# Patch and text embedding moved from a block of its own into the steps of the layers' pipeline, and the layer norm's x made on ACT

## The diff under test

The embedding block is gone. The patches are cut in 9 blocks of 128, and each block, like the text of each group of four samples, is a set of steps in iterations -4 to 3 of the linear layer's lists: `GA` gathers four samples' coefficients (POOL), `TS`/`TE` do their softmax (DVE, ACT), `ET`/`EX` transpose and mix the text (PE, ACT); `ES`, `EW`, `EP`, `EA`, `EV`, `EZ` are the patch statistics, their power, the projection, its eviction with the first norm folded in, the second power and the second norm. A block's tokens go from SBUF straight into `hid` by DMA. The host hands the patches in two layouts, plain for the statistics and turned for the matmul, with the weights already turned, so neither is transposed on PE. `LNX` goes from POOL to ACT, as one activation per sample. In the mixture layer `M` writes its maxima as a high and a low part with two further DVE operations. Weights are split into high and low parts between iterations.

```diff
+def blocks_of(g):
+
+    return (0, 1) if g == 0 else (g + 1,)
+
...
+ITERATIONS = range(-4, 2 * NG + 1)
+LINEAR_ONLY = ("EP", "ES", "EA", "EZ", "EW", "EV", "PB", "ET", "EX", "TS", "TE", "GA")
+MIXTURE_ONLY = ("HB", "G", "XV", "M", "MT", "MX", "KM", "OV")
...
 LINEAR_ORDER = dict(
     pe=(
         ("AV", 0, 0), ("S", 0, 1), ("QK", 1, 0), ("TN", 0, 0), ("OUT", -1, 3), ("QK", 1, 1), ("TC", 0, 0),
         ("AV", 0, 1), ("S", 0, 2), ("QK", 1, 2), ("TN", 0, 1), ("OUT", 0, 0), ("QK", 1, 3), ("TC", 0, 1),
-        ("AV", 0, 2), ("S", 0, 3), ("V", 1, 0), ("TN", 0, 2), ("OUT", 0, 1), ("XT", 2), ("TC", 0, 2),
-        ("AV", 0, 3), ("S", 1, 0), ("V", 1, 1), ("TN", 0, 3), ("OUT", 0, 2), ("TC", 0, 3),
+        ("AV", 0, 2), ("S", 0, 3), ("V", 1, 0), ("TN", 0, 2), ("OUT", 0, 1), ("XT", 2), ("ET", 4), ("TC", 0, 2),
+        ("AV", 0, 3), ("S", 1, 0), ("V", 1, 1), ("TN", 0, 3), ("EP", 4), ("OUT", 0, 2), ("EX", 4, 0),
+        ("EX", 4, 1), ("TC", 0, 3),
     ),
     act=(
-        ("AV", 0, 0), ("QK", 1, 0), ("QK", 1, 1), ("TC", 0, 0),
-        ("AV", 0, 1), ("QK", 1, 2), ("QK", 1, 3), ("TC", 0, 1),
-        ("AV", 0, 2), ("V", 1, 0), ("XT", 2), ("TC", 0, 2),
-        ("AV", 0, 3), ("V", 1, 1), ("TC", 0, 3),
+        ("TE", 4), ("AV", 0, 0), ("QK", 1, 0), ("QK", 1, 1), ("TC", 0, 0),
+        ("AV", 0, 1), ("QK", 1, 2), ("LNX", 2), ("QK", 1, 3), ("TC", 0, 1),
+        ("AV", 0, 2), ("V", 1, 0), ("XT", 2), ("ET", 4), ("TC", 0, 2),
+        ("AV", 0, 3), ("V", 1, 1), ("EX", 4, 0), ("EX", 4, 1), ("TC", 0, 3),
     ),
     dve=(
-        ("SX", 0, 1), ("TN", 0, 0), ("OUT", -1, 3), ("QK", 1, 0), ("QK", 1, 1),
-        ("SX", 0, 2), ("TN", 0, 1), ("OUT", 0, 0), ("QK", 1, 2), ("QK", 1, 3),
+        ("TS", 4, 0), ("SX", 0, 1), ("TN", 0, 0), ("OUT", -1, 3), ("QK", 1, 0), ("QK", 1, 1), ("TS", 4, 1),
+        ("SX", 0, 2), ("TN", 0, 1), ("OUT", 0, 0), ("QK", 1, 2), ("QK", 1, 3), ("ES", 4),
         ("SX", 0, 3), ("TN", 0, 2), ("OUT", 0, 1), ("XT", 2),
-        ("SX", 1, 0), ("TN", 0, 3), ("OUT", 0, 2), ("LN", 3),
+        ("SX", 1, 0), ("TN", 0, 3), ("OUT", 0, 2), ("LN", 3), ("EA", 4), ("EZ", 4),
     ),
     pool=(
-        ("QM", 1, 0), ("QM", 1, 1), ("LN", 3), ("LNX", 3),
+        ("GA", 4), ("QM", 1, 0), ("QM", 1, 1), ("EW", 4), ("LN", 3), ("EV", 4),
     ),
-    sp=(),
 )
...
+                def EP(g):
+                    for blk in blocks_of(g):
+                        ps = next_a(("EP", g, blk), yt_ready, blk, 0)
+                        pe.wait_ge(x_loaded[blk % RING], 16 * (blk // RING + 1))
+                        if blk == 0:
+                            pe.wait_ge(wg_ready, PCH)
+                        x = xin[blk % RING][:, 0:PD].rearrange("p (c r) -> p c r", c=PCH)
+                        accumulate(ps[:, 0:D], *((x[:, kc], wg[:, kc]) for kc in range(PCH))
+                                   ).then_inc(ep_filled.sem, 1)
+
+                def ET(g):
+                    ps = next_a(("ET", g, 0), coefT_ready, g, 0)
+                    cp_ready.wait(pe, g, 1)
+                    for s in range(G):
+                        mm = nc.tensor.transpose(ps[0:3 * NC, s * TXT:(s + 1) * TXT],
+                                                 cparts[g % 2][:, s].rearrange("p a n -> p (a n)"),
+                                                 ident[0:TXT, 0:TXT])
+                    mm.then_inc(et_filled.sem, 1)
+
+                def EX(g, n):
+                    ps = next_a(("EX", g, n, 0), text_ready, g, n)
+                    if n == 0:
+                        coefT_ready.wait(pe, g, 0)
+                    if g == 0:
+                        pe.wait_ge(prep, 7)
+                    for i in range(2):
+                        s = 2 * n + i
+                        mm = nc.tensor.matmul(ps[0:TXT, i * D:(i + 1) * D], coefT[g % 2][:, s * TXT:(s + 1) * TXT],
+                                              bases[:], start=True, stop=True)
+                    mm.then_inc(ex_filled.sem, 1)
...
+                def LNX(g):
+                    xt_filled.wait(act, g - 1, KC - 1)
+                    ln_rstd.wait(act, g, 1)
+                    for s in range(G):
+                        nc.scalar.activation(xn[:, s], hid[:, sample(g, s)], ACT.Identity, bias=shiftn[:, s:s + 1],
+                                             scale=rstd[:, s:s + 1]).then_inc(xn_ready.sem, 1)
+
+                def TE(g):
+                    ts.wait(act, g, 1)
+                    at = gath[:, G * g:G * g + G]
+                    nc.scalar.activation(at, at, ACT.Exp).then_inc(te.sem, 1)
...
+                    if not is_mixture(g):
+                        for blk in blocks_of(g):
+                            dve.wait_ge(z_landed[blk % 2], landed(blk))
+                        if g == 0:
+                            dve.wait_ge(cls_landed, 16)
+                        text_ready.wait(dve, g, 1)
...
-                        nc.vector.tensor_reduce(mrow[s % 2][:, 2 * p:2 * p + 2, 0:SLOTS], pair(p), AX.X, ALU.max
+                        nc.vector.tensor_reduce(mtop[s % 2][:, 2 * p:2 * p + 2], pair(p), AX.X, ALU.max
                                                 ).then_inc(max_done.sem, 1)
+                    max_done.wait(dve, g, 2 * s + 1)
+                    high = mrow[s % 2][:, :, 0:SLOTS]
+                    nc.vector.tensor_copy(high.bitcast(F32R), mtop[s % 2][:]).then_inc(mpart.sem, 1)
+                    mpart.wait(dve, g, 2 * s)
+                    nc.vector.tensor_tensor(mrow[s % 2][:, :, SLOTS:2 * SLOTS], mtop[s % 2][:], high, ALU.subtract
+                                            ).then_inc(mpart.sem, 1)
 
...
+                def TS(g, n):
+                    at = gath[:, G * g:G * g + G]
+                    wide = [TXT, G, NB]
+                    if n == 0:
+                        dve.wait_ge(gathered[g % 2], 16 * G * (g // 2 + 1))
+                        nc.vector.tensor_reduce(cmax[:], at, AX.X, ALU.max).then_inc(ts.sem, 1)
+                        ts.wait(dve, g, 0)
+                        nc.vector.tensor_tensor(at, at, cmax[:].unsqueeze(2).broadcast_to(wide), ALU.subtract
+                                                ).then_inc(ts.sem, 1)
+                        return
+                    te.wait(dve, g, 0)
+                    nc.vector.tensor_reduce(csum[:], at, AX.X, ALU.add).then_inc(ts.sem, 1)
+                    ts.wait(dve, g, 2)
+                    nc.vector.reciprocal(crec[:], csum[:]).then_inc(ts.sem, 1)
+                    ts.wait(dve, g, 3)
+                    et_filled.wait(dve, g - 2, 0)
+                    nc.vector.tensor_tensor(coef[:, :, 0:NB], at, crec[:].unsqueeze(2).broadcast_to(wide), ALU.mult
+                                            ).then_inc(ts.sem, 1)
+                    ts.wait(dve, g, 4)
+                    high = cparts[g % 2][:, :, 0:3:2]
+                    nc.vector.tensor_copy(high.bitcast(F32R), coef[:].unsqueeze(2).broadcast_to([TXT, G, 2, NC])
+                                          ).then_inc(ts.sem, 1)
+                    ts.wait(dve, g, 5)
+                    nc.vector.tensor_tensor(cparts[g % 2][:, :, 1], coef[:], cparts[g % 2][:, :, 0], ALU.subtract
+                                            ).then_inc(cp_ready.sem, 2)
+
+                def ES(g):
+                    for blk in blocks_of(g):
+                        dve.wait_ge(x_loaded[blk % RING], 16 * (blk // RING + 1))
+                        x = xin[blk % RING][:, PD:2 * PD]
+                        for n in range(2):
+                            nc.vector.bn_stats(pstat[:, blk, n], x[:, n * (PD // 2):(n + 1) * (PD // 2)]
+                                               ).then_inc(p_stats.sem, 1)
+                        p_stats.wait(dve, blk, 1)
+                        nc.vector.bn_aggr(pmv[:, blk], pstat[:, blk].rearrange("p a s -> p (a s)")
+                                          ).then_inc(p_aggr.sem, 1)
+                        p_aggr.wait(dve, blk, 0)
+                        nc.vector.tensor_scalar(pve[:, blk:blk + 1], pmv[:, blk, 1:2], LN_EPS, None, ALU.add
+                                                ).then_inc(p_var.sem, 1)
+                        nc.vector.tensor_scalar(pneg[:, blk:blk + 1], pmv[:, blk, 0:1], -1.0, None, ALU.mult
+                                                ).then_inc(p_var.sem, 1)
+
+                def EA(g):
+                    for blk in blocks_of(g):
+                        zb = z[blk % 2]
+                        ep_filled.wait(dve, blk, 0)
+                        p_var.wait(dve, blk, 1)
+                        if blk == 0:
+                            dve.wait_ge(wsum_ready, 3)
+                        nc.vector.scalar_tensor_tensor(yt[:], wsum[:], pneg[:, blk:blk + 1],
+                                                       ring("EP", g, blk)[:, 0:D], ALU.mult, ALU.add
+                                                       ).then_inc(yt_ready.sem, 1)
+                        yt_ready.wait(dve, blk, 0)
+                        prs_ready.wait(dve, blk, 0)
```

(218 more changed lines are left out.)

834 lines of the change are left out of this document (204 added, 630 removed), and 2 rows, old and new, of the table act.

## The computation

```python
patches = patches.transpose(0, 2, 4, 3, 5, 1).reshape(b, h * w, P * P * C)
z = _layernorm(patches, ln1_g, ln1_b)
z = jnp.einsum('bnp,pe->bne', z, W_proj) + b_proj
z = _layernorm(z, ln2_g, ln2_b)
z = jnp.concatenate([cls, z], axis=1) + pos_emb          # 37 tokens
...
coeff = jax.nn.softmax(coeff_weight[x_txt], axis=-1)      # 77 tokens
txt = jnp.einsum('bsn,nd->bsd', coeff, bases) * scale + lang_bias[lang_id] * 0.1
...
h = jnp.concatenate([z, txt], axis=1)
h = h + _L0_attn_ref(_layernorm(h, axis=-1), wq, wk, wv, wo)
h = h + _L0_ffn_ref(_layernorm(h, axis=-1), gw1, ...)
```

## Where the time went without the edit

| | |
|---|---|
| time, median of 3 runs | 679.56 us (679.26 to 679.79) |
| profiled execution | 679.2 us, span 677.4 us, mean granted clock 0.949 |
| busy | PE 590.9 us (87%), DVE 395.3, ACT 244.9, POOL 328.4 |
| 60 to 80 us | PE 13.61 busy of 20, granted clock 0.83 |
| 80 to 100 us | PE 7.88 of 20, granted clock 0.50 |
| 100 to 120 us | PE 1.82 of 20, granted clock 0.50 |
| 120 to 140 us | PE 16.10 of 20, granted clock 0.81 |
| 160 to 200 us | PE 39.85 of 40, DVE 31.46, ACT 16.16, POOL 25.69, granted clock 1.00 |
| 300 to 600 us | PE 97.7 to 99.9 of every 100, DVE 52.5 to 58.0 |

### One profiled run, no edit

How to read it: one execution, slowest core, us unless ns; L and a number is a source line. 1 busy time by engine, 2 the same in 40 slices (tenths; PEclk the granted TensorE clock), 3 DMA queues, 4 the chain that set the end, 5 groups by cost and what they waited for, 6 DMA issues and landing times.

```text
span 677.4 us, 14631 instructions
## 1 busy us (share of the span) xinstructions
PE 590.9 (87%) x6117; PEld 460.9 (68%) x6117; DVE 395.3 (58%) x866; ACT 244.9 (36%) x468; POOL 328.4 (48%) x329
## 2 busy tenths in 40 slices
PE   0897531699999999899999999999999999999782
PEld 0686330588888888676777878778787787877561
DVE  3478821488878887775564655546555465444531
ACT  1333630343343334432234344343443434333330
POOL 2785503675376337545464654646546365434000
PEclk9998755899999999999999999999999999999987
DMA  8930101000000000000000000000000000000000
GB/s 202 229 82 5 39 24 50 26 6 1 2 2 1 2 2 1 2 1 2 1 1 2 1 30 1 24 7 1 30 1 25 6 1 30 2 25 4 22 9 28
DMA packets 22442, 15.78 MB, mean 23 GB/s; under 512 B 12737, under 2 KB 21514, under 8 KB 22378
## 3 DMA queue, kind: packets, MB, share of 16 engines
q1 hardware_dynamic: 21624, 14.80, 8.5%
q0 software_dynamic: 736, 0.05, 0.2%
q10 hardware_dynamic: 18, 0.01, 0.0%
HBM read 9.89 MB, written 4.95 MB: 22 GB/s over the span
## 4 chain that ended last, share of the span: by engine, by line
PE 70%; DVE 7%; POOL 3%; ACT 1%; issue 1%; ACTq 0%; POOLq 0%; DVEq 0%
PE a_psA L884 27%; PE a_psS L937 13%; PE a_psO L884 9%; PE a_psO L1014 8%; PE a_psN L1025 4%; DVE a_probs L1153 3%; PE a_psN L1032 3%; POOL a_xn L1258 2%; PE a_psA L893 2%; PE a_psS L955 2%; PE a_psN L884 2%; DVE a_mrow L1161 1%; POOL a_q_half L1265 1%; PE a_psA L971 1%; DVE a_ctxt L1214 1%
## 5 line engine op out<-in xcount | busy, mean ns | idle before, releaser
L1265 POOL TENSOR_SCALAR a_q_half<-a_q_full,a_parity 128x456 f32<-128x456 f32 x64 | 94.0, 1481 | 55.9 <-ACT a_q_full L1072 55.9
L1258 POOL TENSOR_SCALAR a_xn<-hid,a_mv,a_rstd 114x256 f32<-114x256 f32 x64 | 80.6, 1270 | 2.8 <-POOL a_rstd L1252 2.7
L1153 DVE TENSOR_TENSOR a_probs<-a_psS,mask 114x912 f32<-114x912 f32 x64 | 67.9, 1102 | 21.4 <-PE a_psS L937 20.8
L1161 DVE TENSOR_REDUCE a_mrow<-a_psS 114x8 f32<-114x912 f32 x64 | 67.9, 1102 | 17.7 <-PE a_psS L937 17.7
L937 PE MATMUL a_psS<-a_q_half,a_k_full 32*114 32x228 f32 x1024 | 64.9, 369 | 3.6 <-POOL a_q_half L1265 3.6
L1265 POOL TENSOR_SCALAR a_k_half<-a_k_full,a_parity 128x456 f32<-128x456 f32 x32 | 45.2, 1425 | 44.0 <-ACT a_k_full L1072 44.0
L1014 PE MATMUL a_psO<-a_probs,v_ext 114*32 114x114 f32 x2048 | 64.0, 266 | 0.0
L1092 ACT ACTIVATE a_probs<-a_psS 114x912 f32<-114x912 f32 x64 | 56.1, 929 | 21.3 <-PE a_psS L937 21.3
L1106 ACT ACTIVATE a_avT<-a_psO 128x456 f32<-128x456 f32 x64 | 35.3, 551 | 61.7 <-PE a_psO L1014 61.7
L1252 POOL TENSOR_TENSOR a_rstd<-a_ve,lneps_half 114x4 f32<-114x4 f32 x16 | 16.6, 1038 | 82.7 <-DVE a_ve L1140 82.6
L1212 DVE RECIPROCAL a_rden<-a_psN 114x16 f32<-114x16 f32 x32 | 8.2, 256 | 82.2 <-PE a_psN L1025 82.2
(11 more groups left out here) (238 smaller groups left out, 1398.7 us busy)
## 6 DMA issues: line engine op xcount, KB each, us to landing
ximg<-in_x SPq DMA_DIRECT2D x6, 576.0 KB, 7.4
out<-hid SPq DMA_DIRECT2D x8, 308.0 KB
hid<-tok_scratch SPq DMA_DIRECT2D x2, 592.0 KB
out<-hid SPq DMA_DIRECT2D x8, 148.0 KB
tok_scratch<-y SPq DMA_DIRECT2D x2, 576.0 KB, 4.0
wraw<-in_L_tok_W_proj SPq DMA_DIRECT2D x3, 256.0 KB, 9.1
pos<-in_L_tok_pos_emb SPq DMA_DIRECT2D x1, 576.0 KB, 9.7
coef<-in_L_txt_coeff_weight,idx POOLq DMA_INDIRECT x22
```

The costliest lines, as they stand in the source:

```text
L1153: nc.vector.tensor_tensor(of_pair(probs[s % 2], p), pair(p), k["mask"][:].unsqueeze(1).unsqueeze(1).broadcast_to([T, 2, SLOTS, T]), ALU.mu ...
L1161: nc.vector.tensor_reduce(mrow[s % 2][:, 2 * p:2 * p + 2, 0:SLOTS], pair(p), AX.X, ALU.max).then_inc(max_done.sem, 1)
L1258: nc.gpsimd.tensor_scalar(xn[:, s], hid[:, sample(g, s)], mv[:, s, 0:1], rstd[:, s:s + 1], ALU.subtract, ALU.mult).then_inc(xn_ready.sem, 1)
L1265: ins = nc.gpsimd.tensor_scalar(half[tensor][g % 2][:, cc, par], full[tensor][g % 2][:, cc], parity[:, par:par + 1], None, ALU.mult)
```

## Timing with the edit

Slower: a run takes 6.6% more time than it did.

The kernel went from 679.41 us (678.87 to 679.79) to 723.83 us (720.67 to 727.33), four runs each: a ratio of 1.0656, interval 1.0604 to 1.0708. It is slower by 44 us.

What follows compares the result with a forecast made beforehand. It took the embedding wholly before the layers, then a full PE, as the bounds. 679.6 - 33 + 48 - 2.5 + 1 = about 693 us, taken as 690 us for possibly better start-up overlap, range 664 to 710.

Steps and rivals of the forecast that it cites:

- Iterations 0 to 3: Linear layer carrying embedding of groups 4 to 7: 37 us for iterations 0 to 2, 30 for 3, 48 us lost.
- two small DVE operations in M: Mixture layer: two further DVE operations roughly use up their slack, about +1 us in all; the layer else stays PE-bound.
- this chain: Each iteration's turn: EA 1.8 us, power 1.1, four gathers 5, landing about 2, TS 0.5, run serially; PE has some 4 beside.
- Start-up: Before iteration 0: four short iterations replace the embedding block; first TN moves from 140.96 to about 108 us, gaining 33 us.
- The passage to the mixture layer: Between the layers: PE waits for 4.94 us of x on POOL; four ACT activations are about 2.5 us shorter.
- The strongest other way: Gathers off the chain: iterations 0 to 3 grow only by PE's added 3.8 us each, 15 us; total 660 us.

Runs made afterwards that it cites:

- the kernel without the long waits: Changed kernel with gathers issued one iteration earlier and EA and EV ahead of LN: 664.72 us, ratio 0.9745 to the kernel before.

## Looking back

### Why the prediction had the direction and the mechanism right and missed the size

In short: the forecast was 690 us and 723.8 us were measured. Two terms failed. Iterations 0 to 3 were put at 48 us longer and are 60.9 us longer, because PE does not run through their other steps without a stop or at full clock, as was assumed; and two small DVE operations in M were put at 1 us, on the ground that they fit into slack, and cost 11 to 13 us, because that slack is not there in most samples.

**The main cause of the slowdown is one position in a list: the gathers.** The changed kernel gathers a group's text coefficients at the head of POOL's list and uses them at the head of DVE's list of the same iteration. POOL gets there only after the power of the last patch block, which waits for the last DVE step of the iteration before. So at every turn EA on DVE, the power, four gathers of about 1.3 us each, their landing, the softmax's first step and ACT's exponential run one after the other, and PE's eviction stands behind them. DVE waited 55.3 us in 7 turns. With the gathers issued one iteration earlier (the first group's ahead of the lists) and nothing else changed, the kernel took 667.2 us instead of 723.8, and the 6.6% loss against the kernel before became a gain of 2.2% (ratio 0.9784). The prediction named this chain, and that part stands.

**Start-up, forecast 33 us shorter: 29.6, in part by luck.** It was 59.4 us shorter (139.5 to 80.1) with the gathers early, so the same chain ate half of it too: 34.2 of DVE's 55.3 us of waiting lie here, in four turns. The prediction priced the chain only in iterations 0 to 3 and gave one figure for the start-up, without a working; that the short iterations overlap far better than it had laid out made up for the waits that it did not name.

**Iterations 0 to 3, forecast 3 x 13.8 + 7 = 48 us longer: the term was mis-sized, they are 60.9 us longer.** The forecast lengths were 37, 37, 37 and 30 us; the measured ones are 41.1, 39.3, 38.7 and 33.2. What failed is not the turn but the rest of the iteration. From the first TN to the end of the projection the changed kernel needs 24.8, 25.6, 24.8 and 25.6 us in the four iterations; for iterations 1 and 2 (busy us of PE, PE's weight loads, DVE, ACT and POOL; the last three columns are clock, DMA share, GB/s):

```profile
151.67:177.22 25.55, 24.14 (x245) 20.25 (x246) 17.37 (x39) 10.38 (x23) 6.94 (x6) 0.90 0.01 1
...
191.01:215.85 24.84, 23.50 (x245) 19.55 (x246) 18.06 (x39) 10.44 (x23) 6.92 (x6) 0.93 0.01 1
```

The same steps took 18.7 us before, all busy (163.50 to 182.20); with the projection's 2.6 us and the text transposes' 0.4 us they would be 21.7. The prediction had assumed that PE runs through this part without a stop. It is 13.9 us longer over the four iterations, which is as much as the whole miss of 12.9 us. About 1.4 us of each is PE's waiting, mostly for `xnT_low` before the text transposes, and the larger rest is PE's busy time, stretched by a clock of 0.89 to 0.93. Which of the added steps on ACT and DVE causes the wait was not tested: the four activations of LNX on ACT (161.36 to 163.12) and the patch statistics on DVE (164.85 to 165.79) both stand in the chain ahead of it, and no run put LNX back on POOL.

The turn itself, from the end of the projection to the next first TN, takes 16.5, 13.8 and 13.8 us after iterations 0, 1 and 2. The forecast leaves 37 - 21.7 = 15.3 us for it, so its chain was priced well in total. In its parts: EA is five operations and not four, 1.9 us in all against the 1.8 forecast; the power took 0.7 us and not 1.1; the four gathers 4.9 to 5.1 us against 5. From the start of the last issue to the release of DVE 2.3 to 2.4 us passed in the second and third turn, but 4.5 us in the first (145.92 to 150.47), where a patch block's 896 KB load is issued at the same time.

The clock fell at the turns. Over the 14 us around each of the first three turns the granted clock was 0.69, 0.75 and 0.83 on average. In the first turn it was near 0.5, the 1.2 GHz level, behind PE's wait of 2.5 us for `yt` (second line) and again behind its wait of 7.0 us for `avT` (first line; the same columns):

```profile
152.00:156.00 4.00, 4.00 (x13) 3.40 (x12) 2.60 (x6) 0.40 (x1) 0.44 (x1) 0.50 0.00 0
...
139.60:143.20 3.60, 3.60 (x51) 2.52 (x49) 1.49 (x5) 0.68 (x2) 2.54 (x8) 0.53 0.01 2
```

The AV and S products took 1.75 and 1.86 us in the second of these windows, against 0.92 and 0.97 in undisturbed iterations.

**The mixture layer, forecast +1 us for two further DVE operations per sample: they cost 11 to 13 us.** The changed kernel needs 283.7 us from first to last store against 274.1 before; with these operations alone taken back it needs 272.5 us, 11.2 less. Ahead of the first store they cost another 1.8 us (from iteration 4 to the first store 164.9 us with them and 163.1 without). Of these 13.0 us, 1.7 lie between the last two stores, where that run had a granted clock of 0.94 and the kernel before and the changed kernel 0.88, so 11.4 us (9.6 and 1.8) is the better figure; the medians, 723.8 and 712.8, differ by 11.0. The step that failed is the overlap. I had seen 0.6 us of room between the end of a maximum and MT in one place of the trace before (427.29 to 427.89 us), taken that place for all, and so concluded that 0.4 us fits. The chain of the changed kernel runs through exactly these operations:

```profile
416.76 2.13 DVE mtop L785 x2
418.91 0.19 DVE mrow L789
419.12 0.17 DVE mrow L791
419.30 0.56 DVE xvs L828
419.90 0.32 PE psA L500
```

PE's waits between the first and last store, before and after:

```profile
PE a_psA L971 <- DVE a_mrow L1161: 5.8, 3, 1.9
```

```profile
PE psA L500 <- DVE mrow L791: 11.4, 15, 2.4
...
PE psA L500 <- DVE xvs L828: 1.7, 5, 0.3
```

Three waits became fifteen, and five more for `xvs`, in 28 samples. In most samples there was no room: the maxima, the two operations and `xvs` run into PE's next step without a gap, and a group of four samples takes 43.3 us instead of 41.9, 0.36 us per sample for the 0.4 us added.

**The passage to the mixture layer, forecast 2.5 us shorter: the wait was mis-sized.** The prediction took the 4.94 us that POOL spends on x there for PE's wait. In the trace before, PE waits for x on POOL once after iteration 3, for 1.6 us, so 2.5 us could not come back:

```profile
PE a_psA L893 <- POOL a_xn L1258: 1.6, 1, 1.6
```

That wait is gone. But with M as before the change the stretch from iteration 4 to the first store still takes 163.1 us against 162.3: PE is idle for 4.0 us in it instead of 5.1, and busy for 159.1 instead of 157.2. Part of that is a clock of 0.50 over the stretch's first 3.7 us, right behind the last wait for `yt`.

**The sum.** The start-up is 3.4 us off, the iterations 12.9, M 10.4 and the passage with the rest 3.5, 30 us together; the forecast sum was 693 us and 723.8 us were measured. In the iterations the mechanism was the forecast one and the size was off; in M and at the passage a place in the schedule was read wrongly. The forecast added durations of single instructions and left no room for what one wait causes next.

**The strongest other way, 660 us if the gathers are off the chain, came near, partly by luck.** With the gathers early the kernel took 667.2 us, with EA ahead of LN as well 664.7 us. But the start-up gained 26 us more than I allowed, and the four iterations together grew by 35.4 us (126.9 against 91.5) where 15 were forecast; M took another 10. The two iteration stretches, before and with the gathers early (the same columns as above):

```profile
139.49:230.96 91.47, 90.87 (x1140) 74.68 (x1140) 73.19 (x150) 37.22 (x82) 54.02 (x39) 1.00 0.01 2
```

```profile
80.10:206.96 126.86, 110.33 (x1214) 88.33 (x1216) 94.75 (x233) 53.74 (x119) 49.03 (x53) 0.96 0.07 20
```

PE's busy time grew by 19.5 us, 4.9 per iteration at a clock of 0.96, which is not far from the 3.8 us of added work that were forecast. The other 15.9 us are time in which PE stood idle, and the forecast had none.

The Trainium skill, page "Perfetto Trace Analysis", section "DMA Instruction — SWDGE (GPSIMD)", says that the end which the profiler gives for such a DMA is the end of writing descriptors and not of moving data. The trace agrees: the last gather's bar ends at 146.88 us and its data let DVE start at 150.47 us. The Trainium skill's page "TensorE: Matmul & The Clock Gate", section "HAM oscillation — how this bites in real kernels", describes a kernel whose repeated waits for data let the clock fall each time, so that the work behind each wait runs slowly. The trace agrees in kind: 0.53 and 0.50 were granted behind the two waits of the first turn, and 1.00 from 160 to 200 us in the kernel without the long waits.

### What to carry to other kernels

When preparatory work is folded into a pipeline's lists, look at the first step of each engine's list and ask what released it: a transfer issued and awaited in the same iteration closes a loop over the turn of the iteration, and moving the issue one iteration ahead took it off the chain. Here that needed no further buffer, since `gath` has a place for every sample; where the destination is reused, it needs one more. Before two small operations are put between a result and the step that waits for it, read the room at every such place of the iteration, not at one. And where a dense engine gets a new wait, count the slower clock behind it as part of the wait's price.

### What the runs showed of the hardware that I had not expected

- An indirect gather of 77 rows takes POOL as long as one of 112 rows: 0.96 us and 0.30 us to the next, against 0.92 and 0.30 to 0.31 before. So 32 gathers of 77 rows cost 41 us of POOL where 22 of 112 rows cost 28 us before; here the cost went by the count of instructions.
- A power on POOL over 128 x 1 took 0.55 to 0.72 us, over 114 x 4 1.04 us and over 96 x 6 1.33 to 1.57 us.
- In the changed kernel PE's wait of 2.5 us for `yt` stands at the end of iterations 0, 1, 2 and 3. After iterations 0, 1 and 3 the AV behind it took 1.75 us (granted clock 0.53 after iteration 0), after iteration 2 it took 0.99 us; so the length of that one wait does not decide it. PE's other wait in the iteration, for `xnT_low`, was 1.4 us where the AV was slow and 0.9 us where it was not. In the kernel with both moves, where no wait of PE was longer than 1.4 us, the clock stayed at 1.00 from 100 to 240 us.
